# State-space layer with a routed expert layer: bc_T copy and row scatter re-timed, TensorE's order within a step changed, batch loop written out

### What does this kernel compute?

```python
# x: (8, 512, 128); 256 inner channels, 16 states, 8 experts
xz = layernorm(x) @ in_proj_w.T + in_proj_b; x_in, z = split(xz, 2)
xc = silu(causal_conv4(x_in) + conv_b)
dt_low, Bm, Cm = split(xc @ x_proj_w.T)          # 64, 16, 16
dt = softplus(dt_low @ dt_proj_w.T + dt_proj_b)
def step(h, (xt, dtt, Bt, Ct)):                  # scan over 512 positions
    A_bar = exp(dtt[..., None] * A)
    h = A_bar * h + (A_bar - 1) / A * Bt[:, None, :] * xt[..., None]
    y = einsum('bds,bs->bd', h, Ct) + D * xt
x = x + (y * silu(z)) @ out_proj_w.T + out_proj_b
# expert layer: each token goes to its argmax expert
x2 = layernorm(x); e = argmax(x2 @ Wr + br); gate = softmax(x2 @ Wr + br)[e]
out = x + gate * (gelu(x2 @ W1[e] + b1[e]) @ W2[e] + b2[e])
```

### What does the change do?

Five edits. (1) The two-batch hardware loops of all five engines become Python loops, so that the batches 1 to 6 are written out in the program. (2) In a step TensorE makes both halves of the next dv, and only then a part of a sum; the first term of a group is split over two steps, one half in each, beginning one step earlier, and the second term stays in its step, behind the second dv half. (3) VectorE's copy of bc_T moves from step 10 to step 11, and GpSimd's first delta of the next batch from step 11 to 12. (4) GpSimd's second delta moves from step 15 of the batch before to step 1 of its own, and the third and fourth from steps 1 and 5 to 5 and 9. (5) The scatter of a batch's rows, four indirect transfers, moves from step 15, right behind VectorE's `place` of the same step, to steps 4 and 6 of the next batch, two transfers in each; in the last batch the scatter of batch 6 stays in step 12. The diff is cut; the loops of the engines that it leaves out change as the first one does.

```diff
--- before.py
+++ after.py
@@ -344,7 +344,7 @@
             for g in range(3):
                 load_c(0, 0, g)
             body(0, 0, first=True)
-            with sp.Fori(0, (NB - 2) // 2) as i:
+            for i in range((NB - 2) // 2):
                 body(2 * i + 1, 1)
                 body(2 * i + 2, 0)
             body(NB - 1, 1, last=True)
@@ -541,16 +541,16 @@
                                             skip_group_check=True)
                 last.then_inc(dv_ready, 1)
-            def add_term(n, g, term, tail=False):
+            def add_term(n, g, term, tail=False, halves=(0, 1)):
                 if term == 0:
                     pe.wait_ge(prod_pool, NP_ * n + g + 1)
                 elif tail:
                     pe.wait_ge(prod_vec, H * NV * n + vec_halves(4 * g + 4))
                 else:
                     pe.wait_ge(trio_added, GROUPS * n + g + 1)
-                if g == 0 and term == 0 and not early(n):
+                if g == 0 and term == 0 and halves[0] == 0 and not early(n):
                     pe.wait_ge(y_ready, n)
-                for h in range(H):
+                for h in halves:
                     weights = ident if term == 1 else diag[:, h, g, :]
                     nc.tensor.matmul(ysum[:, h, :], weights, prod[(2, 3)[term]][:, h, :],
                                      start=(g == 0 and term == 0), stop=(g == GROUPS - 1 and term == 1),
@@ -564,12 +564,14 @@
                     ahead_of = (b, p, s + 1) if s < S - 1 else (n, 1 - p, 0)
                     if ahead_of[0] is not None:
                         difference(*ahead_of, 0)
-                    if s >= 4 and s % 4 in (1, 2):
-                        add_term(b, s // 4 - 1, s % 4 - 1)
-                    elif s in (1, 2) and not first:
-                        add_term(b - 1, GROUPS - 1, s - 1)
                     if ahead_of[0] is not None:
                         difference(*ahead_of, 1)
+                    if s % 4 < 3 and (s >= 4 or not first):
+                        of, g = (b, s // 4 - 1) if s >= 4 else (b - 1, GROUPS - 1)
+                        if s % 4 < 2:
+                            add_term(of, g, 0, halves=(s % 4,))
+                        else:
+                            add_term(of, g, 1)
                     if first and s == 0:
                         q_matmul(0, 1)
                     if n is not None and s == 2:
...
@@ -1205,7 +1207,7 @@
                         statistics(n, q)
                     if t is not None and s == 3:
                         finish_y(t, q)
-                    if n is not None and s == 10:
+                    if n is not None and s == 11:
                         copy_bcT(n)
                     if n is not None and s == 13:
                         softplus_sum(n, q, 0)
...
@@ -1386,11 +1388,11 @@
                                         const("out_b").unsqueeze(1).to_broadcast([P, TILES, DM]),
                                         ALU.add).then_inc(res_ready, 1)
-            def scatter(t):
+            def scatter(t, tiles=range(TILES)):
                 pool.wait_ge(placed, 9 * t + 8)
                 pool.wait_ge(xn2_ready, t + 1)
                 pool.sem_inc(wait_carrier)
-                for j in range(TILES):
+                for j in tiles:
                     nc.gpsimd.indirect_dma_start(rows_d, bass.IndirectOffsetOnAxis(ap=slot_i[:, j:j + 1], axis=0),
                                                  row[:, j, :], None, bounds_check=ROWS - 1,
                                                  oob_is_err=False).then_inc(scattered, 16)
@@ -1409,22 +1411,20 @@
                         add_pair(b, s // 4)
                     if n is not None and s == 1:
                         rstd(n)
-                    if t is not None and s == 1:
-                        build_delta(b, 2)
+                    if t is not None and s in (1, 5, 9):
+                        build_delta(b, 1 + s // 4)
                     if t is not None and s == 3:
                         residual_bias(t)
                     if t is not None and s == 4:
                         times_gate(t, 1 - p)
-                    if t is not None and s == 5:
-                        build_delta(b, 3)
+                    if t is not None and t > 0 and s in (4, 6):
+                        scatter(t - 1, (s - 4, s - 3))
                     if t is not None and s == (8 if last else 9):
                         rstd_2(t)
-                    if n is not None and s == 11:
+                    if n is not None and s == 12:
                         build_delta(n, 0)
-                    if t is not None and s == (12 if last else 15):
+                    if last and s == 12:
                         scatter(t)
-                    if n is not None and s == 15:
-                        build_delta(n, 1)
             nc.gpsimd.memset(pad[:, :], 0.0).then_inc(pad_zero, 1)
             pool.wait_ge(pad_zero, 1)
...
```

More of the change, by code:

```diff
@@ L630, in _ @@
             body(0, 0, first=True)
-            with pe.Fori(0, (NB - 2) // 2) as i:
+            for i in range((NB - 2) // 2):
                 body(2 * i + 1, 1)
@@ L881, in _ @@
             body(0, 0, first=True)
-            with act.Fori(0, (NB - 2) // 2) as i:
+            for i in range((NB - 2) // 2):
                 body(2 * i + 1, 1)
@@ L1262, in _ @@
             body(0, 0, first=True)
-            with dve.Fori(0, (NB - 2) // 2) as i:
+            for i in range((NB - 2) // 2):
                 body(2 * i + 1, 1)
@@ L1441, in _ @@
             body(0, 0, first=True)
-            with pool.Fori(0, (NB - 2) // 2) as i:
+            for i in range((NB - 2) // 2):
                 body(2 * i + 1, 1)
```

### What does the profiler show before the change?

The page is one execution under the profiler, slowest core; times in us unless marked ns, Lnnn a source line. Parts: engine busy times, 40 slices in busy tenths (PEclk is TensorE's granted clock), DMA queues, the critical chain, the costliest instruction groups (busy, mean ns, idle before and its releaser), DMA issues.

```text
span 742.7 us, 12238 instructions
## 1 busy us (share of the span) xinstructions
PE 635.0 (85%) x3704; PEld 472.8 (64%) x3704; DVE 583.5 (79%) x998; ACT 383.3 (52%) x702; POOL 463.2 (62%) x284
## 2 busy tenths in 40 slices
PE   3679988999699869987998799869987798798994
PEld 1257656676467656765666567656765576487994
DVE  5088799779777988797878798888779899777663
ACT  2645665286237724662566355735484341285662
POOL 1274449764894489448944894579466966155553
PEclk9869999999899989999999899999999999999998
DMA  4320132032302130223023301330042032325330
GB/s 163 126 117 0 69 118 72 0 116 72 100 0 116 72 100 0 105 81 99 0 74 112 100 0 47 139 99 0 2 169 77 24 143 93 121 80 144 95 100 15
DMA packets 24941, 58.69 MB, mean 79 GB/s; under 512 B 3118, under 2 KB 17458, under 8 KB 20800
## 3 DMA queue, kind: packets, MB, share of 16 engines
q1 hardware_dynamic: 21376, 50.40, 20.3%
q0 software_dynamic: 3088, 7.39, 2.8%
q10 hardware_dynamic: 432, 0.40, 0.2%
HBM read 49.47 MB, written 9.22 MB: 79 GB/s over the span
## 4 chain that ended last, share of the span: by engine, by line
PE 52%; DVE 15%; issue 12%; POOL 7%; ACT 7%; DMA 4%; DVEq 1%; SPq 1%; POOLq 0%; ACTq 0%
PE dv L539 19%; PE ysum L555 11%; PE bank L416 8%; DVE dv L987 4%; DVE prod L1006 4%; POOL big L1354 2%; PE bank L452 2%; PE bank L437 2%; PE bank L426 2%; PE bank L444 2%; PE ysum L668 2%; PE dv L654 2%; POOL rows_d L1394 2%; POOL prod L1375 2%; DVE k_pool L987 2%
## 5 line engine op out<-in xcount | busy, mean ns | idle before, releaser
L539 PEld LDWEIGHTS dv<-big,xcT 128*128 128x128 f32 x2048 | 264.8, 200 | 124.8 <-DVE prod L1006 70.2
L539 PE MATMUL dv<-big,xcT 128*128 128x129 f32 (+1 forms) x2048 | 284.4, 289 | 54.8 <-DVE prod L1006 54.7
L987 DVE TENSOR_TENSOR_SCAN dv<-dv,a_bar 128x512 f32<-128x512 f32 x192 | 232.5, 1219 | 36.5 <-PE dv L539 27.8
L812 ACT ACTIVATE a_bar<-dt,neg_a 128x512 f32<-128x512 f32 x256 | 168.3, 713 | 107.3 <-DVE dv L987 57.3
L1006 DVE SCALAR_TENSOR_TENSOR prod<-dv,inv_a,big 128x512 f32<-128x512 f32 x192 | 139.4, 726 | 16.1 <-POOL prod L1375 16.1
L1364 POOL TENSOR_TENSOR prod<-k_pool,big 128x1024 f32<-128x1024 f32 x32 | 75.5, 2358 | 103.3 <-DVE k_pool L987 103.3
L1354 POOL TENSOR_TENSOR big<-pack,bc_T 128x2064 f32<-128x2064 f32 x32 | 119.4, 3737 | 24.5 <-DVE bc_T L951 24.4
L1375 POOL TENSOR_TENSOR prod<-prod 128x1024 f32<-128x1024 f32 x31 | 73.1, 2359 | 35.3 <-DVE prod L1006 35.0
L987 DVE TENSOR_TENSOR_SCAN k_pool<-dv,a_bar 128x512 f32<-128x512 f32 x64 | 77.7, 1214 | 4.9 <-PE dv L539 4.9
L1369 POOL TENSOR_TENSOR prod<-prod 128x1024 f32<-128x1024 f32 x31 | 73.1, 2359 | 0.0
L555 PE MATMUL ysum<-prod,diag 128*128 128x512 f32 x128 | 68.5, 662 | 0.0
(11 more groups left out here) (177 smaller groups left out, 796.1 us busy)
## 6 DMA issues: line engine op xcount, KB each, us to landing
big<-c_scratch SPq DMA_DIRECT2D x32, 1024.0 KB, 5.6
big<-experts_d SPq DMA_DIRECT2D x8, 578.0 KB, 4.3
x_in<-x_d SPq DMA_DIRECT2D x8, 256.0 KB, 5.0
x_res<-x_d SPq DMA_DIRECT2D x8, 256.0 KB, 6.2
xcT<-rows_d SPq DMA_DIRECT2D x15, 129.0 KB, 2.1
skip<-rows_d SPq DMA_DIRECT2D x15, 129.0 KB, 2.2
gate_z<-rows_d SPq DMA_DIRECT2D x10, 129.0 KB, 2.1
rows_d<-pad POOLq DMA_DIRECT2D x1, 1032.0 KB, 10.9
```

Of the source, the lines that this page charges most:

```text
L539: last = nc.tensor.matmul(to[:, j * P:j * P + w], xcT[p][:, j, h * P:(h + 1) * P], delta[:, s, j, 0:w], start=(j == 0), stop=(j == TILES - 1),
L812: nc.scalar.activation(a_bar[(2 * s + h) % RING][:, :], dt[p][:, h, :], ACT.Exp, scale=neg_a[:, at:at + 1]).then_inc(abar_ready, 1)
L987: nc.vector.tensor_tensor_scan(to, dv[h][s % 2][:, :], a_bar[(2 * s + h) % RING][:, :], 0.0, ALU.add, ALU.mult).then_inc(scanned, 1)
```

### What were the times without the change?

| | |
|---|---|
| time, median of 3 runs | 742.12 us (740.94 to 742.91) |
| profiled execution: time, span | 744.54 us, 742.7 us |
| TensorE matmul (PE) busy | 635.0 us, 85% |
| VectorE (DVE) busy | 583.5 us, 79% |
| GpSimd (POOL) busy | 463.2 us, 62% |
| ScalarE (ACT) busy | 383.3 us, 52% |
| mean granted TensorE clock | 0.947 of full speed |
| chain that ended last | PE 52%, DVE 15%, issue 12%, POOL 7%, ACT 7%, DMA 4% |

### What happened to the run time?

Run time went down by 3.4%.

| | before | after |
|---|---|---|
| time, median | 742.51 us (740.94 to 745.56) | 717.21 us (715.08 to 720.1) |
| ratio | | 0.9657, 95% interval 0.9609 to 0.9705 |
| profiled span | 742.7 us | 714.3 us |
| PE, DVE, ACT, POOL busy | 635.0, 583.5, 383.3, 463.2 us | 622.1, 583.0, 383.4, 464.9 us |
| mean granted TensorE clock | 0.947 | 0.959 |

What follows compares the result with a forecast made beforehand. TensorE was taken to set the pace in 40 us of a batch of about 76 us, VectorE in the other 36. Terms 14 + 7 + 6 = 27 us gave 742 - 27 = 715 us, between 698 and 732 us.

Steps and rivals of the forecast that it cites:

- a part in which TensorE is full: From 276 to 316 us of a batch TensorE is busy all 40 us at full clock; this part can hardly shrink.
- Its bound for that part: From 240 to 276 us, where TensorE follows VectorE, VectorE's holes can be won, at most 9.6 us a batch.
- the bc_T copy: VectorE's copy, one step later, loses its 24.9 us wait for TensorE's transpose; half counted, 14 us over seven batches.
- the loop edges: At the edge of a loop pass VectorE idles 2.43 us; three edges written out give 3 x 2.4 = 7 us.
- 6 us for GpSimd: Between two batches, scatter and delta no longer delay GpSimd's sums, for which VectorE's products waited 11.5 us; half, 6 us.
- a stall of TensorE: With the later bc_T copy, the transposes of the rows, which need bc_T, may stall TensorE for about a microsecond.
- TensorE's order: Both dv halves first shortens VectorE's 23.4 us of dv waits, but where TensorE is full; given nothing.
- The way to the other side: Steps 4 to 9: GpSimd delivers late, earlier first terms block TensorE's queue; 2 us a batch beyond what is won, 756 us.

### Why was the prediction right, and its sum only by chance?

**The total.** 715 us was forecast, with 698 to 732 us as the range, and 717.2 us measured, a ratio of 0.9657. The picture of the batch was right: a part in which TensorE is full and sets the pace, and a part in which VectorE's idle time can be won. Its bound for that part was misread: 9.6 of 36 us is what TensorE idles there, VectorE's holes are 4.4 us (busy 31.6 of 36); the gain was 4.0 us a batch. The three terms of the sum, 14 us for the bc_T copy, 7 us for the loop edges and 6 us for GpSimd, were each wrong, and that they add up to 27 us, beside 25 us measured, is luck.

**The main cause.** Most of the gain comes from moving GpSimd's scatter and second delta away from the boundary between two batches. With them, the other deltas and the written-out loops alone, the kernel took 724.8 us against 742.7 us, 18 of the 25 us (16 by the ratio of 0.978), while with the loops alone written out it took 742.4 us. Before, GpSimd's sum of products stood behind four indirect transfers and a delta of 3.7 us, and VectorE idled 3.29 us for it at a boundary without a loop edge; the stretch over the boundary fell from 19.5 to 16.4 us. The prediction gave this 6 us, half of the 11.5 us that the table of waits showed for five boundaries. The failed step: it took the wait that the table named for the whole wait. Behind a loop edge the same queue showed only 0.78 us, because VectorE had idled 2.43 us at the edge first. About 3.2 us stood at each of five boundaries and 4.6 us at the last one with a scatter in front of it: with the loops alone written out VectorE's waits for this sum are 21.2 us in all.

The Trainium skill, PSUM — Partial Sum Buffer, section Engine vs sequencer instructions, says that the queues of ScalarE, VectorE and GpSimd are strictly first in, first out. The trace agrees: the sum's last input was done at 341.34 us and the sum started at 348.16 us, when the delta ahead of it had ended.

**The loop edges.** 3 x 2.4 = 7 us were forecast. With the loops alone written out the kernel took 742.36 us, ratio 1.0002 (0.9985 to 1.0019): nothing. Two things were wrong. The trace shows the idle time only where the loop goes back, twice in this kernel and not three times. And that time was counted as a term of its own, when it overlapped GpSimd's. It became worth something once the scatter had gone: with two passes of the loop put back into the changed kernel, the batch at the edge took 74.18 us and not 71.66. By an estimate from these 2.5 us, the two edges are 5 of the 18 us that the scatter, the deltas and the loops gave together; the scatter and the deltas were not run with the loops left in.

**The bc_T copy.** VectorE's copy of B for the next batch was moved one step later, and 14 us were forecast for the 24.9 us that VectorE had waited there for TensorE's transpose. With the copy moved and the loops written out the kernel took 746.4 us, 0.5% slower than before; beside scatter and deltas the later copy gave nothing (724.5 and 724.8 us). The failed step was to take half of VectorE's wait as won, though VectorE did not set the pace there. TensorE's turn of bc_mul starts 16.15 to 16.17 us behind VectorE's `residual_moments` (step 9) in every trace, early copy or late, because it waits for ScalarE, which in the kernel before had worked for 12 us up to there without a pause above 0.16 us. So VectorE only waited elsewhere: its waits for dv, the differences that TensorE makes, rose from 22 to 46 us in six batches, by as much as the wait for bc_T had been. The prediction did name the cost that comes with it, a stall of TensorE, and put it at about a microsecond: TensorE's stop before the turn of bc_mul grew from 1.06 to 2.83 us. Behind it the granted clock was below full in every batch, so that TensorE's sum, 1.88 us at full clock, took up to 3.62 us; before, that was so in three of six batches.

**TensorE's order.** Making both dv halves first and the sum behind them was forecast to give nothing, because it shortens VectorE's waits only where TensorE is full. Without the copy that is so: with the order, but bc_T as before, the kernel took 728.0 us, ratio 0.9788, beside 0.978 without either. Together they give 7 us: without the order the kernel took 724.5 us, with it 717.2 us. The traces show where the two go together. The copy takes 1.1 to 1.3 us out of the steps 9 to 13 (20.0 to 18.8 us), but with the old order the slow sum lies between the two dv halves that VectorE needs, and the next two steps take 10.7 to 12.2 us; with the new order both dv halves come first and they take 9.16 us. The clock is not all of it: at a granted clock of 0.80 to 0.82 the two steps take 12.1 to 12.2 us with the old order and 9.8 to 9.9 us with the new, the latter in two batches of the kernel with two loop passes put back. The order has a price too, 0.9 us in TensorE's full stretch, the steps 3 to 9 (26.4 to 27.3 us), with and without the copy. It arises in step 2. The old order did the sum of 1.88 us between the two dv halves, and the second half followed without a stop; now TensorE stands there for VectorE's product and does the sum behind it:

```profile
263.79 1.16 PE L539 MATMUL dv<-big,xcT 128*128 128x129 f32 x8 [0.61 <-DVE prod L1008]
264.79 1.88 PE L555 MATMUL ysum<-prod,pack 128*128 128x512 f32 x4
```

When VectorE begins y, TensorE is 0.9 us further back in its queue (it starts the next projection, the row `bank<-xn_pad`, 1.08 us after y and not 0.19 us), and from that projection to the dv of step 9 both kernels take 21.40 us.

**The way to the other side.** It was that GpSimd, with the scatter and a delta more in the steps 4 to 9, would hold up the full stretch, to 756 us. This cost nothing. With the scatter and the deltas moved and TensorE's old order GpSimd is busy there for 25.2 of 26.4 us and was for 19.6 of 26.4: the stretch did not grow.

What stays open: how the gain is shared between the scatter and the second delta. Either is longer than the 3.3 us of the wait (3.7 us the delta, some 5 us the transfers), so that one of the two might have done. Open too is what the late copy would give with the old order at full clock, since no batch of it ran so, and why the granted clock fell in some batches and not in others.

### What carries over to other kernels?

Two idle times that follow each other on one engine at one place hide each other: a table of waits then shows too little of both, and removing one gives nothing until the other goes. Compare a batch with the stall and one without it, from the same instruction to the same instruction, before a price is put on it. An engine's wait is not a gain to be had by letting it do something else first, as long as another engine fixes when the work behind can go on: measure whether that point (here TensorE's turn of bc_mul, 16.16 us behind the moments) moves at all. Look for the work that stands in a queue ahead of what others wait for, as the scatter did on GpSimd and the sum between two dv halves on TensorE.

### What did the runs show of the hardware?

Where a loop of this kernel's size goes back, VectorE idles 2.40 to 2.53 us for nothing that the profile shows, and entering or leaving the loop shows no such time. The Trainium skill, Advanced Engine Details and Errata, section Control Flow Timing, gives about 108 ns for a compare-and-branch. The trace has some twenty times that at the loop's end, so more than the branch stands there; what that is, no run here shows.

TensorE's granted clock was not the same from batch to batch at one place, and the stop in front of it did not decide it alone. Behind a stop of 1.06 us before the turn of bc_mul it was 0.92 to 0.95 in the stretch from choose to place (steps 13 to 15) in three of six batches, and 1.00 in the others; behind 2.83 us it was 0.81 to 0.92 in all twelve; behind 2.10 us it was 1.00 in six of six batches of the full change, and 0.80 and 0.81 in two of six with two loop passes put back; behind 0.33 us (the order without the copy) 1.00 in six of six. A sum of 3.62 us beside 1.88 us at full clock ran at the lower of the engine's two levels, 1.2 GHz, for most of its length. What it costs the kernel depends on who waits: 0.5 us a batch in the kernel before, up to 3 us with the late copy and the old order.
